# Keys' projection and denominators' turn in one unit step with the queries' projection

### What is the reference?

```python
x = x + 0.5 * ffn0(layernorm(x))
x = x + causal_attention(layernorm(x))
x = x + 0.5 * ffn0(layernorm(x))
x = x + 0.5 * switch_head(layernorm(x))      # job 0
x = x + mamba(layernorm(x))
x = x + 0.5 * switch_head(layernorm(x))      # job 1

def switch_head(x):                          # 16 heads of 64, 512 tokens a core
    q = einsum('btc,hdc->bhtd', x, Wq)
    k = einsum('btc,hdc->bhtd', x, Wk)
    v = ...                                  # top 2 of 8 experts mixed for each head
    scores = einsum('bhid,bhjd->bhij', q * scale, k)
    probs = softmax(scores)
    attn = einsum('bhij,bhjd->bihd', probs, v)
    ...                                      # top 2 output experts, summed over the heads
```

### Which lines change?

The keys' projection of pairs 3 to 7 goes from step 8p - 9 to step 8p - 5, where the queries' projection of the pair is. The denominators' turn of a pair goes from step 8p + 15 to 8p + 19, at most step 63; the last pair's stays. The value turn stands at 8p + 3, the same step for another pair. In the steady part, step 3 of each 8 has in this order `vturn`, `den_turn`, `pq`, `pk`, and step 7 has no piece.

```diff
             + [((-10, 0, -1)[p] if p < 3 else 8 * p - 5, "pq", p) for p in range(PAIRS)]
-            + [((-9, 0, -2)[p] if p < 3 else 8 * p - 9, "pk", p) for p in range(PAIRS)]
+            + [((-9, 0, -2)[p] if p < 3 else 8 * p - 5, "pk", p) for p in range(PAIRS)]
...
             + [((9, 13)[p] if p < 2 else 8 * p + 3, "vturn", p) for p in range(PAIRS)]
             + [(max(11, 4 * a + 9) if a < HALF - 3 else (63, 65, 68)[a - HALF + 3], "att", a) for a in range(HALF)]
-            + [(8 * p + 15, "den_turn", p) for p in range(PAIRS - 1)] + [(UNITS + 2, "den_turn", PAIRS - 1)]
+            + [(min(8 * p + 19, UNITS - 1), "den_turn", p) for p in range(PAIRS - 1)] + [(UNITS + 2, "den_turn", PAIRS - 1)]
```

### What does the profiler show before the change?

How to read it: one execution, slowest core, us unless ns; L and a number is a source line. 1 busy time by engine, 2 the same in 40 slices (tenths; PEclk the granted TensorE clock), 3 DMA queues, 4 the chain that set the end, 5 groups by cost and what they waited for, 6 DMA issues and landing times.

```text
span 380.7 us, 10015 instructions; the slowest of 8 cores (378.1 to 380.7 us)
## 1 busy us (share of the span) xinstructions
PE 346.2 (91%) x3935; PEld 246.3 (65%) x3935; DVE 290.3 (76%) x507; ACT 261.6 (69%) x611; POOL 93.6 (25%) x110
## 2 busy tenths in 40 slices
PE   2589889899999999999879989888899999999997
PEld 0268456566776776689646666556566676676687
DVE  4975969886899877653699989779876998867551
ACT  1156218698889899821598898238698988988811
POOL 3131220000000294000059999010000000591000
PEclk9989989999999999999998999999999999999999
DMA  4910000300000000000054400000300000000001
GB/s 88 216 23 2 0 2 3 57 3 2 0 4 0 2 3 3 2 3 2 0 121 161 111 2 0 2 2 1 59 2 2 1 2 2 2 3 2 3 3 29
DMA packets 18670, 8.76 MB, mean 23 GB/s; under 512 B 11632, under 2 KB 17328, under 8 KB 18624
## 3 DMA queue, kind: packets, MB, share of 16 engines
q1 hardware_dynamic: 16624, 7.40, 8.7%
q10 hardware_dynamic: 2000, 0.72, 0.7%
HBM read 7.30 MB, written 0.82 MB: 21 GB/s over the span
## 4 chain that ended last, share of the span: by engine, by line
PE 73%; DVE 13%; issue 5%; ACT 4%; POOL 3%; DMA 1%; SPq 0%; DVEq 0%; ACTq 0%; POOLq 0%
PE ps L735 16%; PE ps L704 14%; PE ps L722 8%; PE ps L686 5%; PE ps L749 5%; PE ps L855 4%; PE ps L991 3%; PE ps L998 3%; PE ps L951 2%; PE ps L861 2%; POOL arena L509 2%; PE ps L845 1%; PE ps L802 1%; DMA x_main<-in_L_attn_x_dram 1%; ACT prob L1076 1%
## 5 line engine op out<-in xcount | busy, mean ns | idle before, releaser
L1296 DVE TENSOR_REDUCE nmax<-ps 128x2 f32<-128x1024 f32 x64 | 78.3, 1223 | 31.8 <-PE ps L704 31.4
L1076 ACT ACTIVATE prob<-ps,nmax 128x512 f32<-128x512 f32 x128 | 87.6, 695 | 2.6 <-DVE nmax L1296 2.4
L588 POOL TENSOR_TENSOR arena<-chosen_o,token_of 128x512 f32<-128x512 f32 x32 | 32.9, 1074 | 157.8 <-DVE chosen_o L1384 157.8
L735 PE MATMUL ps<-probT,v_sb 128*64 128x256 f32 x512 | 62.3, 385 | 0.1
L704 PE MATMUL ps<-qk 64*128 64x512 f32 x336 | 54.1, 426 | 2.4 <-ACT prob L1076 2.4
L722 PEld LDWEIGHTS ps<-ident,prob 64*128 64x128 f32 x1024 | 41.5, 138 | 11.9 <-issue 4.4
L284 DVE COPY probT<-ps 128x512 f32<-128x512 f32 x64 | 43.5, 680 | 6.9 <-PE ps L722 6.9
L1244 ACT ACTIVATE probT<-ps 128x512 f32<-128x512 f32 x64 | 38.7, 605 | 12.1 <-PE ps L722 12.0
L735 PEld LDWEIGHTS ps<-probT,v_sb 128*64 128x64 f32 x512 | 34.3, 136 | 16.1 <-issue 0.3
L722 PE MATMUL ps<-ident,prob 64*128 64x64 f32 x1024 | 42.9, 223 | 0.9 <-issue 0.7
L704 PEld LDWEIGHTS ps<-qk 64*128 64x128 f32 x336 | 27.4, 185 | 22.0 <-issue 10.0
(11 more groups left out here) (222 smaller groups left out, 566.5 us busy)
## 6 DMA issues: line engine op xcount, KB each, us to landing
region_c<-rows_d SPq DMA_DIRECT2D x6, 512.0 KB, 6.9
region_c<-in_L_ffn_Wq_dram SPq DMA_DIRECT2D x1, 512.0 KB, 12.5
region_c<-in_L_ffn_Wk_dram SPq DMA_DIRECT2D x1, 512.0 KB, 14.2
gates_d<-gate_o SPq DMA_DIRECT2D x2, 256.0 KB, 3.1
chosen_o<-gates_d SPq DMA_DIRECT2D x2, 256.0 KB, 5.5
region_c<-rows_d SPq DMA_DIRECT2D x2, 256.0 KB, 6.7
x_main<-in_L_attn_x_dram SPq DMA_DIRECT2D x2, 128.0 KB, 3.9
region_c<-in_L_ffn_Wv_dram ACTq DMA_DIRECT2D x1, 256.0 KB, 8.8
```

What stands on the lines that cost most here:

```text
L588: pool.tensor_tensor(diag_o[:, b * GB:(b + 1) * GB, o], per_token.rearrange("p g (t e) -> p g t e", t=1).broadcast_to([P, GB, TM, E]), tok ...
L735: ins = pe.matmul(bank[o * DH:(o + 1) * DH, 0:2 * P], v_sb[:, p % 2, o, k % 2, k // 2 * DH:(k // 2 + 1) * DH], probT[:, v % PROBT + o:v % ...
L1076: act.activation(prob[:, v % NB, :], ps[:, SB + v % 4, :], ACT.Exp, bias=nmax[:, p, j, o:o + 1], accum_out=den[:, p, j, o:o + 1]).then_inc ...
L1296: dve.tensor_reduce(nmax[:, p, j, :], ps[:, SB + 2 * w % 4:SB + 2 * w % 4 + 2, :], X, ALU.max, negate=True).then_inc(sem("row_max"), 1)
```

### How long did it take before?

| | |
|---|---|
| time, median of 3 (lowest to highest) | 384.07 us (382.58 to 384.22) |
| profiled execution: time, span | 382.55 us, 380.7 us |
| busy share of the span | PE 91%, VectorE 76%, ScalarE 69%, GpSimd 25% |
| chain of work that ended last | PE 73%, VectorE 13%, issue 5%, ScalarE 4% |
| one pair, 119.80 to 131.30 us | PE 11.50 us busy, VectorE 10.50, ScalarE 10.50, clock 1.00 |
| row maximum (L1296) | 64 times, mean 1223 ns |
| taking the values' turn (L1170) | 0.59 us |
| PE idle in the page before scores (L704) | 2.4 us in all |

### What was predicted before the run?

TensorE was taken as the bound; the waits less what the emptied step gives back left 2.3 to 3.0 us a pair, ten times, 23 to 30 us, likeliest 26: 384.1 + 26 = 410 us, range 399 to 418.

### What happened to the run time?

The edit cost 7.8% of the run time.

| | kernel before | kernel after |
|---|---|---|
| time, median (lowest to highest) | 384.14 us (382.58 to 385.14), 6 runs | 414.44 us (413.74 to 415.29), 6 runs |
| span of the profiled execution | 380.7 us | 412.2 us |
| PE busy over the span | 346.2 us, 91% | 349.2 us, 85% |
| chain that ended last: PE, VectorE, issue | 73%, 13%, 5% | 59%, 17%, 11% |

The ratio is 1.0782, 95% interval 1.0753 to 1.0811: the change costs 30.3 us. PE is busy 3.0 us longer, the span is 31.5 us longer: TensorE hardly works more, it stands. The last row follows the chain of work that ended last; "issue" there is time in which an engine waited for nothing that the profile shows. In a pair of the changed kernel two such stretches stand out, 0.90 us from 113.92 and 1.11 us from 118.47, and VectorE's row maximum of 1.22 us runs in both.

The account below looks back on a forecast made before the run.

Parts of the forecast that it names:

- TensorE never rests in this part: Where the change acts, a pair of heads takes 11.5 us of back-to-back TensorE work, so every microsecond it stands is lost.
- the pieces of the crowded step share two spare PSUM banks that alternate: Four pieces in one step: queries' projection gets the value turn's bank, keys' projection the denominators', next attend the queries' projection's.
- First wait: Queries' projection waits for ScalarE's value copy, starting at about 109.3 instead of 108.36; scores start 1.6 us late.
- Second wait: Attend waits for VectorE's subtraction freeing the queries' bank, behind the row maximum, ending at 113.8: attend 3.2 us late.
- The emptied step gives back up to 0.88 us a pair: Step that held the keys' projection: at most 0.88 us back, less where the next turn waits for VectorE's copies.
- The break between tile sizes is worth 0.2 us a pair: Keys' projection now stands behind the queries' projection: its work stays, only the tile-size break goes, put at 0.2 us a pair.

### Why the prediction held, and where its sizes were off

The prediction was 410 us, 399 to 418, against 384.1 before; 414.4 us was measured. Step by step:

- **TensorE never rests in this part, so a wait there costs in full.** Held. Before the change a pair took 11.51 us, all of it busy; after it, PE is busy 11.81 of 14.53 us, and ten pairs at 3.02 us make 30.2 of the 30.3 us.
- **Main cause of the measured time: the pieces of the crowded step share two spare PSUM banks that alternate, so a piece waits until another engine has taken out one that was issued just ahead of it.** Held. The two waits named next make 20.0 of the 30.3 us. With the denominators' turn alone moved, a piece of 0.27 us, the kernel took 392.9 us: it shifts the alternation, the queries' projection lands on the values' bank and stands 0.58 us, and the pair is 0.94 us longer. With the values' turn taken out of the crowded step of the changed kernel, that wait is gone. Each time the trace names, as what ended the wait, the taking out of the piece that had the bank before. No run gave these pieces other banks at the same steps.
- **First wait, queries' projection behind ScalarE's copy of the values.** Held: it stands 0.58 us, ten times, 5.8 us, and starts 0.94 us later in the pair, as forecast (109.3 instead of 108.36). Together with the denominators' turn that it follows, this is the 0.94 us of the kernel with that turn alone moved. One condition of it went unsaid, and here luck had a part: the forecast put the copy of the values straight behind ScalarE's copy of turned probabilities, though before the change it came later, behind the first half of a softmax. ScalarE takes it early only in a step that has the denominators' copy. With the keys' projection alone moved it came late again, and the wait was 0.83 us.
- **Second wait, the attend behind VectorE's subtraction, which stands behind the row maximum.** Held, and it is the largest term: 1.42 us, ten times, 14.2 us. The attend was forecast 3.2 us late; from the attend ahead of the crowded step to the one behind it (the first stretch) it is 9.09 us instead of 5.95, so 3.14 us late. The row maximum itself had to wait for the scores, so that VectorE stood idle for 1.90 us with the subtraction behind it in its program. With the subtraction put ahead of the row maximum in the changed kernel and nothing else touched, TensorE no longer stands ahead of the attend and the kernel takes 398.7 us, 15.7 us less.
- **The emptied step gives back up to 0.88 us a pair.** This is the term that was mis-sized, though the forecast said that it would be less where the next turn waits for VectorE's copies: the second stretch, from that attend to the next, through the emptied step, went from 5.56 to 5.44 us and so gave back 0.12 us. The prediction left 2.3 to 3.0 us a pair and took 2.6 as likeliest, so some 0.6 us given back; a pair is 3.02 us longer. In the emptied step the scores now start 1.26 us after those before them instead of 2.29 us, and the next turn of probabilities waits 0.72 us for VectorE. From one scores' start to that turn it was 3.10 us before (112.51 to 115.61) and is 2.92 us after (117.43 to 120.35): scores, row maximum of 1.22 us and copy of 0.68 us stand in a row there, and TensorE's work had been only some 0.2 us longer than that row. With the keys' projection alone moved, and the denominators' turn left in that step, the second stretch is just as long, 5.45 us.
- **The break between tile sizes is worth 0.2 us a pair.** The prediction worked this out from no row. The rows show 0.29 us of TensorE's time: the two projections side by side take 1.59 us from the start of the first to that of the scores, 1.75 us when they stood apart, and in the emptied step the turn of probabilities goes over to the scores in 0.46 us (118.23 to 118.69), where it took 0.59 us to a piece (113.31 to 113.90). The 0.16 us of the first counts, as it stands ahead of the scores, the row maximum and the subtraction that the attend waits for. The 0.13 us of the second is worth nothing: it falls into the stretch that waits for VectorE. That the change of tile size makes these differences was not tested by a run.

The 3.02 us of a pair can so be told by part: 0.95 us from the first wait and the denominators' turn, 1.50 us from the second wait, 0.69 us from the keys' projection, which now stands where TensorE has no slack, less the 0.12 us of the emptied step. The 0.95 is 6.90 less 5.95 us of the first stretch with the denominators alone, the 1.50 is 9.09 less 7.59 with the subtraction first, and 0.69 is the rest, 7.59 less 6.90. The rest was not measured by an edit of its own, but it is near the 0.88 us that the projection took before less the 0.16 us of the break.

Two side forecasts failed on the way. The keys' projection moved alone was to cost 20 to 26 us and cost 31.5: without the denominators' copy in that step the values' copy came later, and it held the keys' projection, which now had its bank, for 0.83 us. And the values' turn put two steps earlier in the changed kernel was to win 6 to 9.5 us and won 2.7: the wait went, but the turn's own 0.59 us came back ahead of the other attend. On top of the edited order of VectorE it won nothing (398.6 against 398.7 us), where the two gains were to add up to 395 to 397.5 us: the subtraction then waited for ScalarE's rounding, which stands behind a softmax.

The Trainium skill, page "Perfetto Trace Analysis", section "Optimization Strategy", says that one gap that keeps coming back on the engine that ought to be full can mean that there is no SBUF or PSUM for the next tile. This case's trace agrees: 1.42 us ahead of the attend, ten times over, for a bank. But the same two banks were enough there once the subtraction stood ahead of the row maximum. The Trainium skill, page "TensorEngine Tiling (Array Packing)", section "PSUM Bottleneck", warns that the copy out of PSUM may become the bottleneck once tiling has made TensorE four times as fast. No run here changed TensorE's speed. In the emptied step it only had 0.88 us less to do, and the outcome is alike: the next turn waits 0.72 us for VectorE's copy, and 0.12 us is given back.

### What carries over to other kernels?

Before moving a piece of work in a software pipeline, write down which buffer each piece gets after the move and who empties it: with a ring of two, one more piece in a step turns the alternation over, and a wait that used to be for something long done becomes one for something just issued. Read the order of the engine that frees the buffer too: here the subtraction took 0.68 us, and what made the wait long was the row maximum ahead of it, 1.22 us and itself waiting for scores that had just been issued. And time taken out of a busy engine's step counts only up to the slack of the other engines' chain through that step: measure that chain from start to start before counting on it.

### What did the runs show of the hardware?

TensorE's granted clock stayed at 1.00, the 2.4 GHz level, in a stretch of 9.09 us in which it was busy 7.09 us and stood 1.42 us at a time. The prediction had listed no cost for it, and there was none. Two groups of three 128x512 products in a row were 0.16 us shorter together than apart, and the 64x64 turns went over to the 64-row scores in 0.46 us, 0.13 us sooner than to a piece of 128 rows.
